# In the layer norms, VectorE adds epsilon to a block's variance ahead of copying that block's centred values

## The edit

The copy of a block's centred values moves behind the epsilon add of the same block. In the fourth layer norm (`i == 3`) it moves behind that block's six small operations. The instructions are the same ones.

```diff
-            def centre(i):
-                for b in range(NB):
-                    dve.wait_ge(S["ln_sq"], 2 * i + b + 1)
-                    dve.tensor_copy(blk(XC, b), PS[b][:]).then_inc(S["ln_xc"], 1)
+            def centre(i, b):
+                dve.wait_ge(S["ln_sq"], 2 * i + b + 1)
+                dve.tensor_copy(blk(XC, b), PS[b][:]).then_inc(S["ln_xc"], 1)
...
                     if i != 3:
                         dve.tensor_scalar(VEPS[:, gs], var, eps, None, ALU.add).then_inc(S["ln_veps"], 1)
+                        centre(i, b)
                         continue
...
                     dve.tensor_scalar(LNT[:, 0, gs], LNT[:, 2, gs], 1e-5, None, ALU.add).then_inc(S["var2_ready"], 1)
+                    centre(i, b)
...
             def layernorm(i, eps):
-                centre(i)
                 variance(i, eps)
                 normalise(i)
...
-            centre(0)
             variance(0, 1e-6)
             normalise(0)
```

## What the kernel has to compute

```python
def _ln_c(v, eps=1e-06):            # ahead of the mixing stages
    m = jnp.mean(v, axis=1, keepdims=True)
    s = jnp.var(v, axis=1, keepdims=True)
    return (v - m) / jnp.sqrt(s + eps)
def _ln_t(v, eps=1e-05):            # ahead of the experts: the same over axis=-1
...
x = x + _L0_conv_ref(_ln_c(x), ...)
t = _to_tokens(x)
t = t + _L0_ffn_ref(_ln_t(t), ...)
...                                 # and so on for L1, L2, L3
```

## Baseline

| what | value |
|---|---|
| time, median of 3 runs | 756.06 us (754.02 to 757.22) |
| profiled execution, its own time | 753.74 us |
| its span | 751.9 us |
| PE busy | 663.6 us (88%) |
| DVE (VectorE) busy | 424.2 us (56%) |
| ACT (ScalarE) busy | 279.8 us (37%) |
| POOL (GpSimd) busy | 267.0 us (36%) |
| epsilon added on DVE to power on POOL, POOL's idle time | 200.5 us |

### Its profile

One profiled execution on the slowest core, in us unless ns is written; L12 is line 12 of the kernel. 1 busy time (PEld: TensorE's weight loads), 2 busy tenths in 40 slices (PEclk: granted clock), 3 DMA queues, 4 the chain that ended last, 5 costly groups with the idle time before them and its releaser, 6 DMA issues.

```text
span 751.9 us, 11541 instructions
## 1 busy us (share of the span) xinstructions
PE 663.6 (88%) x4127; PEld 361.6 (48%) x4127; DVE 424.2 (56%) x705; ACT 279.8 (37%) x517; POOL 267.0 (36%) x204
## 2 busy tenths in 40 slices
PE   8975999899998989985599998999569779999997
PEld 4445888342334323342243444332213548888884
DVE  3027999153336443459989955434738564454542
ACT  1128300045651466456530003665460224444440
POOL 5001566010003211259749933000105125666641
PEclk9986999999999999999999999999869799999998
DMA  8463400105330243212000010542000338777734
GB/s 232 112 154 130 143 1 1 57 0 144 80 85 3 47 117 96 54 56 82 15 0 0 1 56 4 140 110 70 0 1 0 104 93 310 235 244 229 240 97 89
DMA packets 45300, 68.28 MB, mean 91 GB/s; under 512 B 12336, under 2 KB 33456, under 8 KB 45120
## 3 DMA queue, kind: packets, MB, share of 16 engines
q1 hardware_dynamic: 38592, 62.14, 28.3%
q0 software_dynamic: 2496, 3.84, 1.5%
q10 hardware_dynamic: 4160, 1.62, 1.0%
HBM read 58.79 MB, written 13.51 MB: 96 GB/s over the span
## 4 chain that ended last, share of the span: by engine, by line
PE 51%; DVE 24%; issue 6%; DMA 6%; POOL 6%; ACT 4%; SPq 1%; ACTq 1%; DVEq 0%; POOLq 0%
PE psall L934 11%; PE psall L940 10%; PE psall L1177 7%; DVE ARENA L1587 6%; PE psall L1000 4%; PE psall L1199 4%; DVE ARENA L1618 4%; POOL RSTD L609 3%; PE psall L1166 2%; POOL ARENA L669 2%; DMA EW<-in_experts 2%; DVE ARENA L1483 2%; PE psall L882 2%; PE psall L896 1%; ACT ARENA L809 1%
## 5 line engine op out<-in xcount | busy, mean ns | idle before, releaser
L609 POOL TENSOR_TENSOR RSTD<-VEPS,NEGHALF 128x8 f32<-128x8 f32 x16 | 26.0, 1642 | 209.1 <-DVE VEPS L1253 200.5
L718 ACT ACTIVATE GELT<-psall,B 128x512 f32<-128x512 f32 x96 | 58.4, 687 | 64.2 <-PE psall L934 64.2
L711 ACT ACTIVATE SQ<-psall 128x512 f32<-128x512 f32 x16 | 9.6, 597 | 185.5 <-PE psall L896 185.5
L934 PE MATMUL psall<-Z,EW 64*128 64x512 f32 x256 | 65.6, 631 | 3.3 <-ACT GELT L718 1.7
L1177 PE MATMUL psall<-ARENA 64*128 64x128 f32 x468 | 62.4, 280 | 1.5 <-DMA ARENA<-w_rows 1.2
L882 PE MATMUL psall<-CST 128*128 128x512 f32 x130 | 63.0, 631 | 0.0
L1694 DVE TENSOR_TENSOR ARENA<-ARENA,psall 128x512 f32<-128x512 f32 x39 | 26.8, 687 | 60.1 <-ACT ARENA L864 60.1
L1177 PEld LDWEIGHTS psall<-ARENA 64*128 64x128 f32 x468 | 55.0, 187 | 4.3 <-ACT ARENA L847 1.4
L694 POOL DMA_INDIRECT GZ<-z_rows,ROWS x39 | 37.8, 970 | 52.7 <-PE psall L1166 27.5
L669 POOL TENSOR_TENSOR ARENA<-ARENA 128x1024 f32<-128x1024 f32 x21 | 50.4, 2401 | 16.8 <-DVE ARENA L1618 15.5
L1618 DVE TENSOR_TENSOR ARENA<-ARENA,psall 128x1024 f32<-128x1024 f32 x48 | 54.4, 1213 | 2.6 <-ACT psall L798 2.6
(11 more groups left out here) (253 smaller groups left out, 1223.5 us busy)
## 6 DMA issues: line engine op xcount, KB each, us to landing
ARENA<-w_rows SPq DMA_DIRECT2D x39, 576.0 KB
HWTT<-gate_scratch SPq DMA_DIRECT2D x24, 256.0 KB, 3.8
XC<-gate_scratch SPq DMA_DIRECT2D x24, 256.0 KB, 4.1
EW<-in_experts SPq DMA_DIRECT2D x24, 128.5 KB, 3.7
w_rows<-in_swiglu SPq DMA_DIRECT2D x2, 1536.0 KB
z_rows<-ARENA SPq DMA_DIRECT2D x4, 512.0 KB, 5.5
ARENA<-v_scratch SPq DMA_DIRECT2D x32, 55.0 KB
conv_scratch<-ARENA SPq DMA_DIRECT2D x32, 54.0 KB
```

The lines of the kernel that those rows point to most:

```text
L609: pool.tensor_tensor(RSTD[:, gs], VEPS[:, gs], NEGHALF[:, gs], ALU.pow).then_inc(S["ln_rstd"], 1)
L718: act.activation(GEL[u % 8], PS[u % 4][:], ACT.Gelu, bias=B1[:, bass.ds(i * 8 + (m * 16 + (u // 8) * 2 + chunk), 1)]).then_inc(S["gelu_don ...
L934: nc.tensor.matmul(PS[2 * chunk + hf][:], half(w1, hf)[:, chunk * P:(chunk + 1) * P], half(blk(Z, b), hf), start=True, stop=True).then_inc ...
```

## Expected

The prediction took the layer norms' serial chain of waits, through both copies and GpSimd's powers, as the bound. Seven gains of 0.4 us and one of 0.25 sum to 3.05 us; forecast 753.2 us, range 751.0 to 756.0 us.

## Timing with the edit

The edit saved 0.5% of the run time.

| | kernel before | changed kernel |
|---|---|---|
| median of 22 runs | 756.22 us (754.02 to 764.87) | 753.77 us (749.87 to 757.48) |
| ratio to before, 95% interval | 1 | 0.995 (0.9931 to 0.9969) |
| profiled execution, its own time | 753.74 us | 755.8 us |
| span of the profiled execution | 751.9 us | 754.0 us |
| mean granted TensorE clock in it | 0.961 | 0.952 |

The changed kernel is faster by 2.3 to 5.2 us (0.31% to 0.69% of 756.22). The ratio isn't the quotient of the two medians (that would be 0.997): here and in the experiments, its interval says what is settled and the medians give only a rough size. The profiled execution of it is nevertheless 2.1 us longer than that of before, so whole spans can't be set against each other here; the layer norms can, one by one.

A forecast was written before the change was run, and what follows sets the result against it.

The forecast's parts named there:

- The size of one step: In each layer norm, block 0's epsilon add starts 0.4 us earlier, 0.25 us in the last, bringing the powers forward.
- the chain: Waits around the third and fourth layer norms, said to run through both copies of centred values (second 0.69 us) and the powers.
- That VectorE's later copies hold nothing up: In the layer norms, block 1's copy ends about 230.97, the first power about 231.1, so the spread copy isn't held.
- the strongest way to the other side: Later copies hold the spread copy and TensorE's transposes by 0.4 us per layer norm, giving 759.3 us; slower by over 0.5%: 0.05.
- That none of the gain is hidden: All eight layer norms show their whole gain at the end, 3.05 us in all.
- nothing else runs beside a layer norm: In all eight layer norms, the reason given for none of the 3.05 us being hidden.
- The sum: Over the eight layer norms, seven times 0.4 us and once 0.25 us, 3.05 us in all.

## Afterwards

### Why the prediction was right, and where it was not

**The main cause.** The change makes the kernel faster (756.22 to 753.77 us, ratio 0.995, 0.9931 to 0.9969) because GpSimd's first power starts about 0.44 us earlier after the squares in six of the eight layer norms, and 0.26 and 0.34 us earlier in the other two. Before, VectorE made both copies of centred values ahead of both epsilon adds, and the add of block 0 stood behind block 1's copy, although its variances were ready. In the fifth layer norm it started 0.64 us after ScalarE's last square; now it starts at 0.19 us, the two powers start at 0.44 instead of 0.88 us and the last product ends at 5.61 instead of 6.05 us. With VectorE's new order kept and only GpSimd's first power held back until the second add, the kernel took 761.07 us against 756.65 us for the kernel before (ratio 1.0039, 1.0004 to 1.0075): the gain is in the power's start and not in VectorE's order as such. The clock doesn't explain it either: 22 executions of the changed kernel were granted 0.956 on average, and so were 35 of the kernel before, timed beside the later runs.

The Trainium skill, page "PSUM — Partial Sum Buffer", section "Engine vs sequencer instructions", says that VectorE's queue is a strict first-in, first-out one. The trace agrees: the add stood behind the 0.69 us copy in front of it until 0.64 us after the square, while in the changed kernel, with nothing in front of it, it starts at 0.19 us.

**The size of one step: right in five layer norms, too large in two, too small in one.** The prediction took the time at which block 0's variances are ready from the length of TensorE's 16 variance matmuls, 0.4 us ahead of where the add stood. Measured at the last product in the fourth to seventh layer norms: 0.44 us each. The first two gave 0.26 and 0.35 us; there the first add starts at 0.37 and 0.28 us after the square instead of 0.19 us. In those two the squares of the two blocks start 0.86 us apart (1.24 to 2.06 us in the others), and block 0's variance matmuls end 0.25 us after the second square instead of 0.15. In the eighth 0.25 us was forecast, from half of 2.17 us, but in the kernel before block 0's matmuls ended 0.15 us after the square there too, and the powers start 0.44 us earlier. The prediction also read both copies of centred values as part of the chain. Block 0's isn't: in the third layer norm of the kernel before it ended at 228.16, ahead of block 1's square (228.97). With block 0's copy put back in front of its add the kernel took 754.83 us (ratio 0.9962, 0.9927 to 0.9997), and in seven of the eight layer norms the first power started as early after the squares as in the changed kernel.

**That VectorE's later copies hold nothing up: right in all but one.** In the fifth layer norm block 1's copy ends 0.23 us before the first spread copy starts. In the fourth, with its longer run of small operations, the first spread copy did start later after the square (3.12 instead of 2.82 us; 0.3 us, where 0.5 was forecast), but the last product still ended 0.44 us earlier. So the strongest way to the other side, copies that delay the spreads, did not come about.

**That none of the gain is hidden: wrong.** The prediction counted 0.25 us for the eighth layer norm and 0.4 for the third. The eighth's powers started earlier, and yet its end moved by 0.02 us the wrong way. TensorE runs two idle turns there, matmuls that nobody reads, ahead of its transposes. Its clock was granted at a mean of 0.79 over that stretch in both kernels, part of it at the lower level, and the two idle turns end 4.6 us after the square, not at 2.9, later than the first spread copy is over (3.0 us before the change, 2.6 after); the transposes stand behind them. In the changed kernel's profiled execution the same befell the third layer norm (idle turns 3.64 instead of 1.96 us, 0.64 us lost). Whether the change makes that fall of the clock likelier isn't shown; with block 0's copy put back in front, the third ran at the full clock. The step that failed is "nothing else runs beside a layer norm": the idle turns do, and at the lower of the two clock levels (1.2 GHz) they are the longer path.

**The sum.** The forecast was 3.05 us and 753.2 us (756.06 less 3.05 is 753.0; the forecast is 0.2 us off its own sum). Layer norm by layer norm, with the third at the full clock (0.45 us, from the run with block 0's copy back in front), the traces give 0.26 + 0.35 + 0.45 + 0.44 + 0.44 + 0.44 + 0.44 + 0 = 2.8 us. The medians differ by 2.45 us and the ratio's interval runs from 2.3 to 5.2 us, so 2.8 us fits. Nothing here shows where more than 2.8 us would come from, should the true gain lie at the middle of that interval.

**Why the profiled execution is 2.1 us longer all the same.** At the end of the eighth layer norm it was still 0.3 us ahead of the one before (last product at 589.78 instead of 590.08 us). From there to the end it took 164.2 instead of 161.8 us, in a part that the change doesn't touch. Some 1.9 us of that came between 616 and 628 us, where it was granted 0.72 of the clock and the execution before 1.00. An estimate from the mean clocks, 0.952 and 0.961, taking each as a share of time at half the clock: 2 x 0.048 x 754.0 = 72 us at the half level instead of 2 x 0.039 x 751.9 = 59 us. The clock isn't all that moves single executions: over the 22 of the changed kernel its mean lay between 0.951 and 0.964, and the fastest (749.87 us) and the slowest (757.48 us) were granted 0.960 and 0.959.

### What to carry to other kernels

On an in-order engine that feeds a serial chain, put the small operation another engine waits for ahead of the large one that nobody needs yet, as soon as its input is ready. Read the gain from where the next engine starts, and follow it through every other path into the same join, TensorE's filler matmuls among them, at both clock levels. A gain of 0.3% is smaller than what separates two executions of one kernel (749.87 to 757.48 us here): compare the stretch, and time the whole with many runs.

### What the runs showed of the hardware that was not expected

Each layer norm has two turns of matmuls whose result nobody reads. One turn fewer made the changed kernel slower, from a ratio of 0.995 (0.9931 to 0.9969) to one of 1.0002 (0.9973 to 1.0031), medians 753.77 and 758.32 us, and the mean granted clock fell from 0.956 (22 executions) to 0.943 (12). Without the change it fell from 0.956 (35 executions) to 0.943 (12); the median was 759.50 us where the kernel before took 756.65, but that ratio (1.0015, 0.9985 to 1.0046) doesn't settle a loss of time. In the changed kernel the fifth layer norm was at the full clock with two turns (second transposes 0.66 us, after 1.96 us of idle turns) and with one its second transposes took 1.11 us, after 1.10 us of idle turns. The Trainium skill, page "TensorE: Matmul & The Clock Gate", section "What's actually happening", says that the clock is gated by how busy TensorE has lately been; the granted clocks of the two kernels with one turn agree.
